# Attention: score maxima as contraction rows in place of selector products

**Trace summary.** How to read it: one execution, slowest core, us unless ns; L and a number is a source line. 1 busy time by engine, 2 the same in 40 slices (tenths; PEclk the granted TensorE clock), 3 DMA queues, 4 the chain that set the end, 5 groups by cost and what they waited for, 6 DMA issues and landing times. The chain is left out here.

```text
span 634.4 us, 12314 instructions
## 1 busy us (share of the span) xinstructions
PE 500.2 (79%) x4044; PEld 380.5 (60%) x4059; DVE 441.2 (70%) x865; ACT 255.8 (40%) x491; POOL 274.5 (43%) x289
## 2 busy tenths in 40 slices
PE   0524466389999999999998577959579899999946
PEld 0424464256667666767665355747458688888835
DVE  7899967773859595866846266985548577677744
ACT  1312243216272644536263355627625344434431
POOL 2298975726354353425351222321025455555420
PEclk9855776888999999999999979969769899999988
DMA  7200002111120202021120062227542122222239
GB/s 156 76 1 1 0 0 80 29 39 42 27 68 1 68 0 66 0 66 34 33 66 1 1 194 82 66 67 252 166 154 74 55 72 77 80 74 74 58 111 329
DMA packets 29501, 45.02 MB, mean 71 GB/s; under 512 B 4960, under 2 KB 21088, under 8 KB 28960
## 3 DMA queue, kind: packets, MB, share of 16 engines
q1 hardware_dynamic: 23536, 28.00, 15.9%
q0 software_dynamic: 4464, 14.42, 6.8%
q10 hardware_dynamic: 1472, 2.23, 1.1%
HBM read 26.94 MB, written 9.31 MB: 57 GB/s over the span
## 5 line engine op out<-in xcount | busy, mean ns | idle before, releaser
L804 DVE TENSOR_REDUCE at_cm<-psum 128x2 f32<-128x512 f32 (+1 forms) x96 | 60.4, 684 | 48.6 <-remote 47.6
L693 POOL TENSOR_SCALAR_AFFINE_SELECT at_pt<-at_pt 128x512 f32<-128x512 f32 x64 | 43.1, 684 | 59.1 <-ACT at_pt L728 56.9
L728 ACT ACTIVATE at_pt<-psum 128x512 f32<-128x512 f32 x96 | 56.0, 602 | 20.1 <-PE psum L1015 17.3
L1826 POOL DMA_INDIRECT y_scratch<-ex_y,place_i x39 | 38.5, 988 | 51.1 <-DVE ex_y L1979 51.1
L1820 POOL DMA_INDIRECT spare<-x_scratch,fetch_i x37 | 35.9, 971 | 55.4 <-PE ex_ps L1842 45.7
L1869 PE MATMUL ex_ps<-w_all,ex_h_hi 128*128 x156 | 59.4, 414 | 0.4 <-issue 0.4
L472 PE MATMUL psum<-s_a_re,s_zc 128*32 128x64 f32 x512 | 25.4, 297 | 40.2 <-DVE s_a_re L337 29.2
L676 POOL TENSOR_TENSOR at_m<-at_qk,at_rope 128x256 f32<-128x256 f32 x32 | 33.3, 1060 | 54.5 <-DVE at_qk L812 54.5
L1852 PE MATMUL ex_ps<-w_all,ex_x_hi 128*128 x156 | 52.1, 417 | 3.8 <-issue 3.1
L1917 ACT CAST ex_h_hi<-ex_ps 128x512 fp32r<-128x512 f32 x39 | 22.9, 588 | 75.1 <-PE ex_ps L1859 75.1
L1964 DVE TENSOR_TENSOR ex_hb<-ex_ps,shared_place 128x512 f32<-128x512 f32 x39 | 27.0, 692 | 31.9 <-PE ex_ps L1859 16.2
(11 more groups left out here) (293 smaller groups left out, 1446.4 us busy)
## 6 DMA issues: line engine op xcount, KB each, us to landing
wst<-in_rw SPq DMA_DIRECT2D x16, 512.0 KB, 3.8
at_km<-at_ka SPq DMA_DIRECT2D x32, 128.0 KB, 2.6
at_qm<-at_qc SPq DMA_DIRECT2D x32, 128.0 KB, 2.5
x_scratch<-shared_place POOLq DMA_DIRECT2D x4, 512.0 KB, 3.6
shared_place<-in_b_all POOLq DMA_DIRECT2D x1, 2048.0 KB, 7.9
shared_place<-y_scratch SPq DMA_DIRECT2D x8, 256.0 KB, 8.1
out<-h_all SPq DMA_DIRECT2D x8, 256.0 KB, 3.9
s_c_re<-in_x_t SPq DMA_DIRECT2D x2, 512.0 KB, 7.3
```

Source lines behind the costliest of these rows:

```text
L693: g.affine_select(out=d, in_=d, compare_op=ALU.is_ge, fill=0.0, base=0, pattern=[[0, 4], [1, P]], channel_multiplier=-1).then_inc(msk_g, 1)
L728: act.activation(pt[n % 2][:, c * 512:(c + 1) * 512], ps[:, SCORE + u % 4, :], ACT.Exp, scale=1.0 / math.sqrt(HS)).then_inc(ex_a, 1)
L804: v.tensor_reduce(dst, ps[:, SCORE + u % 4].rearrange("p (h k) -> p h k", h=4 if c == 0 else 2), AX_X, ALU.max).then_inc(mx_v, 1)
L1826: g.indirect_dma_start(out=y_dram, out_offset=bass.IndirectOffsetOnAxis(ap=place_i[:, i:i + 1], axis=0), in_=yo[i % 2][:], in_offset=None) ...
```

**Old kernel.**

| | before |
|---|---|
| median of 3 runs | 634.27 us (631.2 to 635.22) |
| profiled execution, its own time | 636.12 us |
| profiled execution, span | 634.4 us |
| PE busy | 500.2 us (79%) |
| DVE busy | 441.2 us (70%) |
| ACT busy | 255.8 us (40%) |
| POOL busy | 274.5 us (43%) |

**Computes.**

```python
h = S4D(x)                                        # (8, 256, 256)
q, k, v = split(layernorm(h) @ W_attn.T + b_attn) # 16 heads x 16
q, k = rope(q), rope(k)
scores = einsum('bhqd,bhkd->bhqk', q, k) / sqrt(16)
w = softmax(where(causal, scores, -inf))          # over the keys
h = h + einsum('bhqk,bhkd->bhqd', w, v) @ W_o.T + b_o
h = h + moe(layernorm(h))                         # 8 experts, top 2, one shared
```

**Modification.** The selector products and their constant go. The negated maxima, now in fp32, are turned and copied as before, and then eight small transfers (four on SyncE's queue, four on ScalarE's) carry them into rows 16 (high part) and 17 (low part) of each head's block in a second query buffer `q2`; the same two rows of `kb` hold ones. `q2` is filled with the high query part by four further transfers a batch, and is cleared once per buffer by GpSimd. The low-key product reads `q2` in place of `qm`. The q/k/v product of the next batch's second token tile moves from ahead of the output product to behind the turning of the maxima.

```diff
-        selb = sb("at_select_b", [P, NH, P], BF16)
+        q2 = [sb(f"at_q2{i}", [P, NG, 4, SEQ], F32R) for i in range(2)]
-        cb = sb("at_cb", [P, NT, 2, NH], BF16)
-        cz = sb("at_cz", [P, SEQ], BF16)
+        cb = sb("at_cb", [P, NT, 2, NH])
+        cz = sb("at_cz", [2 * NH, SEQ], F32R)
...
+        def maximum_rows(eng, par, part):
+            for j in range(4):
+                eng.dma_start(q2[par][bass.ds(32 * j + HS + part, 1), :, j, :].bitcast(F32),
+                              cz[NH * part + j:NH * part + NH:4].bitcast(F32)).then_inc(max_in, 16)
...
 SyncE, step:
+                if back:
+                    sp.wait_ge(cz_a, b + 1)
+                    maximum_rows(sp, par, 0)
...
+                if isinstance(b, int):
+                    sp.wait_ge(masks_2, f + 1)
+                for j in range(4):
+                    rows = slice(32 * j, 32 * j + HS)
+                    sp.dma_start(q2[new][rows, :, j, :].bitcast(F32), qc[rows].bitcast(F32)).then_inc(q2_in, 16)
...
 GpSimd:
-            g.memset(st_kb[:, :, :, 1, :], 0.0).then_inc(prep, 1)
+            g.memset(st_kb[:, :, :, 1, 0:2], 1.0).then_inc(prep, 1)
+            g.memset(st_kb[:, :, :, 1, 2:], 0.0).then_inc(prep, 1)
...
                     if isinstance(b, int):
                         g.memset(qm[1 - par][:].bitcast(F32), 0.0).then_inc(masks, 1)
+                        g.memset(q2[1 - par][:].bitcast(F32), 0.0).then_inc(masks_2, 1)
...
 ScalarE, step:
-                    act.copy(cz[0:32, :], ps[0:32, PV_BANK, 0:P].bitcast(BF16)).then_inc(cz_a, 1)
+                    act.copy(cz[:], ps[0:2 * NH, PV_BANK, 0:SEQ]).then_inc(cz_a, 1)
+                    act.wait_ge(cz_a, b + 1)
+                    maximum_rows(act, par, 1)
                     exponentials(0)
...
 VectorE, step: behind the maxima, the output sum (tail) now comes ahead of qkv_out(1)
...
 TensorE, scores:
-                        for i, j in enumerate(heads_):
-                            pe.matmul(out[:, i * width:(i + 1) * width], selb[:, 4 * n + j, :],
-                                      cz[:, SEQ - width:SEQ], start=i == 0, stop=False, skip_group_check=True)
-                        pe.matmul(out, ka[par][:, n, keys], x, start=False, stop=False, skip_group_check=True)
-                        pe.matmul(out, kb[par][:, n, keys], x, start=False, stop=True,
-                                  skip_group_check=True).then_inc(sc_ps, 1)
+                        y = q2[par][:, n, 2 * c:2 * c + 2, :] if c < 2 else q2[par][:, n, :, P:SEQ]
+                        pe.matmul(out, ka[par][:, n, keys], x, start=True, stop=False)
+                        pe.matmul(out, kb[par][:, n, keys], y, start=False, stop=True).then_inc(sc_ps, 1)
...
 TensorE, step:
                     maxima(3)
-                if front:
-                    qkv(1)
                 if tail:
...
                     last.then_inc(cz_ps, 1)
+                if front:
+                    qkv(1)
+                if back:
                     pe.wait_ge(qm_in, 64 * b + 64)
-                if back:
-                    pe.wait_ge(cz_a, b + 1)
+                    pe.wait_ge(q2_in, 64 * b + 64)
+                    pe.wait_ge(max_in, 128 * b + 128)
                     scores(0)
```

More of the change, by code:

```diff
@@ L500, in wait_reuse, with attention_phase @@
         eng.wait_ge(semaphore, value)
-def attention_phase(nc, w_hi, w_lo, ps, b_qkv, b_o, rope, idn, ident_b, mask_b, select_b, h_all, stats2):
+def attention_phase(nc, w_hi, w_lo, ps, b_qkv, b_o, rope, idn, ident_b, mask_b, h_all, stats2):
     with ExitStack() as ctx:
@@ L576, in attention_phase @@
         qm_in = sem("at_qm_in")
+        q2_in = sem("at_q2_in")
+        masks_2 = sem("at_masks_2")
+        max_in = sem("at_max_in")
         km_in = sem("at_km_in")
@@ L630, in _ @@
             for dst, src in ((bq[:], b_qkv.unsqueeze(0).to_broadcast([P, 3 * DM])), (cs[:], rope), (idb[:], ident_b),
-                             (maskb[:], mask_b), (selb[:], select_b), (bo[:], b_o.unsqueeze(0).to_broadcast([P, DM]))):
+                             (maskb[:], mask_b), (bo[:], b_o.unsqueeze(0).to_broadcast([P, DM]))):
                 sp.dma_start(dst, src).then_inc(const_in, 16)
@@ L652, in _ @@
             g.memset(mhalf[:], -0.5).then_inc(prep, 1)
-            g.memset(cz[:], 0.0).then_inc(prep, 1)
-            g.memset(st_kb[:, :, :, 1, :], 0.0).then_inc(prep, 1)
+            g.memset(st_kb[:, :, :, 1, 0:2], 1.0).then_inc(prep, 1)
+            g.memset(st_kb[:, :, :, 1, 2:], 0.0).then_inc(prep, 1)
             for t in vx:
@@ L662, in _ @@
             g.memset(km[:].bitcast(F32), 0.0).then_inc(masks, 1)
-            g.wait_ge(const_in, 16 * 6)
+            g.wait_ge(const_in, 16 * 5)
             def step(b, par, front, back, tail):
@@ L809, in qkv_out @@
                     if isinstance(b, int):
-                        v.wait_ge(const_in, 16 * 6)
+                        v.wait_ge(const_in, 16 * 5)
                     v.wait_ge(qk_ps, NT * f + t + 1)
@@ L876, in step @@
                     v.wait_ge(mx_v, UNITS * b + UNITS)
-                    v.tensor_scalar(cb[:, :, 0, :], cm[:], -1.0, None, ALU.mult).then_inc(cb_v, 1)
+                    v.tensor_scalar(cb[:, :, 0, :].bitcast(F32R), cm[:], -1.0, None, ALU.mult).then_inc(cb_v, 1)
                     v.wait_ge(cb_v, 2 * b + 1)
-                    v.scalar_tensor_tensor(out=cb[:, :, 1, :], in0=cm[:], scalar=-1.0, in1=cb[:, :, 0, :],
+                    v.scalar_tensor_tensor(out=cb[:, :, 1, :].bitcast(F32R), in0=cm[:], scalar=-1.0, in1=cb[:, :, 0, :],
                                            op0=ALU.mult, op1=ALU.subtract).then_inc(cb_v, 1)
+                if tail:
+                    v.wait_ge(o_ps, z + 1)
+                    v.wait_ge(hb_g, z + 1)
+                    tok = h_all[:, bass.ds(NT * z, NT), :]
+                    v.tensor_tensor(tok, ps[:, WORK + 1, :].rearrange("p (t d) -> p t d", t=NT), tok,
+                                    ALU.add).then_inc(o_v, 1)
                 if front:
@@ L887, in step @@
                     variances(range(NT, TILES), range(VAR_FIRST, TILES))
[L888 to L893, removed]
                 if front:
@@ L941, in qkv @@
                     if isinstance(b, int):
-                        pe.wait_ge(const_in, 16 * 6)
+                        pe.wait_ge(const_in, 16 * 5)
                     pe.wait_ge(xhi_s, f + 1)
@@ L1008, in scores @@
                         x = qm[par][:, n, 2 * c:2 * c + 2, :] if c < 2 else qm[par][:, n, :, P:SEQ]
-                        heads_ = (2 * c, 2 * c + 1) if c < 2 else range(4)
-                        width = SEQ if c < 2 else P
-                        for i, j in enumerate(heads_):
-                            pe.matmul(out[:, i * width:(i + 1) * width], selb[:, 4 * n + j, :],
-                                      cz[:, SEQ - width:SEQ], start=i == 0, stop=False, skip_group_check=True)
-                        pe.matmul(out, ka[par][:, n, keys], x, start=False, stop=False, skip_group_check=True)
-                        pe.matmul(out, kb[par][:, n, keys], x, start=False, stop=True,
-                                  skip_group_check=True).then_inc(sc_ps, 1)
+                        y = q2[par][:, n, 2 * c:2 * c + 2, :] if c < 2 else q2[par][:, n, :, P:SEQ]
+                        pe.matmul(out, ka[par][:, n, keys], x, start=True, stop=False)
+                        pe.matmul(out, kb[par][:, n, keys], y, start=False, stop=True).then_inc(sc_ps, 1)
                 def weigh(s, vals, n):
@@ L1086, in step @@
                     for t in range(NT):
-                        last = pe.transpose(ps[0:32, PV_BANK, t * P // 2:(t + 1) * P // 2].bitcast(BF16),
-                                            cb[:, t].rearrange("p c h -> p (c h)"), idb[:])
+                        last = pe.transpose(ps[0:2 * NH, PV_BANK, t * P:(t + 1) * P],
+                                            cb[:, t].rearrange("p c h -> p (c h)"), idn[:])
                     last.then_inc(cz_ps, 1)
+                if front:
+                    qkv(1)
+                if back:
                     pe.wait_ge(qm_in, 64 * b + 64)
-                if back:
-                    pe.wait_ge(cz_a, b + 1)
+                    pe.wait_ge(q2_in, 64 * b + 64)
+                    pe.wait_ge(max_in, 128 * b + 128)
                     scores(0)
@@ L2002, in tower_kernel @@
 def tower_kernel(nc, x_t, a_real_t, a_imag_t, b_t, log_dt, w_qkv, b_qkv, w_o, b_o, router_w, router_b,
-                 sw1, sw2, sb1_t, sb2_t, rw1, rw2, b1_all, b2_all, rope, ident, ident_b, mask_b, select_b, tri_b,
+                 sw1, sw2, sb1_t, sb2_t, rw1, rw2, b1_all, b2_all, rope, ident, ident_b, mask_b, tri_b,
                  rank8, tile_no, lanes_h, pair_code, out):
@@ L2025, in tower_kernel @@
                           h_all)
-            attention_phase(nc, w_hi, w_lo, psum, b_qkv, b_o, rope, idn, ident_b, mask_b, select_b,
```

(6 more changed lines are left out.)

**Predicted.** TensorE was taken to set the pace in each batch's second half. 2.4 - 2.2 = +0.2 us a batch, 2 us in all, plus 2 us clearing, less 1 us constants: +3 us, 637 us, between 625 and 650 us.

**Outcome.** Run time went up by 4.9%.

The changed kernel took 665.96 us (median of four runs, 664.95 to 666.92) against 634.75 us before (median of four runs, one more than above), a ratio of 1.0491 with a 95% interval of 1.0451 to 1.053: slower. The profiled execution took 666.92 us with a span of 665.2 us, 30.8 us more than before. TensorE was busy for 485.5 us, 14.7 us less than before, and the kernel still got longer.

The account below looks back on a forecast made before the run.

Parts of the forecast that it names:

- the size of the transfer wait: Between the copy of the turned maxima and the first score product: eight transfers start the scores some 2.4 us later.
- The rival that the prediction named: Eight transfers land 4 us after the copy, not 2.5, or GpSimd's later rotation holds staging: 649 us; no separate chance.
- The selectors' worth: Score units on TensorE: 0.71 us falls to about 0.47, 2.9 us a batch, of which about 2.2 us kept.
- The moved q/k/v product: Ahead of the scores: moving it takes nothing off the path and delays the second rotation and ScalarE's staging; no size.
- Clearing the second query buffer: On GpSimd ahead of the first masks: adds an estimated 2 us once.
- The constants no longer loaded: Selector constants that need no loading any more: give back about 1 us.

**Why the prediction was wrong.**

The main cause of the slowdown is the issue and landing of eight small transfers, four on each of two queues, between ScalarE's copy of the score maxima and the first product of the scores. In the changed kernel TensorE starts on the scores 4.35 us behind the end of the copy, before it started 0.15 us behind it; without the transfers, all else as changed, the kernel took 644.8 us in place of 665.96 us, and with one transfer on each queue in place of four 645.97 us.

- **The step that failed: the size of the transfer wait.** The prediction took 2.52 us, the duration of a group of four transfers in the trace before, as the time until four had landed, and put the scores 2.4 us later. That duration is only their issue, one behind the other on the queue. In the changed kernel SyncE's four took 2.96 us to issue, and the product that waited for them started another 1.37 us after that. The Trainium skill, "Perfetto Trace Analysis", section "DMA Instruction — HWDGE (DVE, Sync)", says that the profiled slice of such an instruction leaves out the movement of the data; the trace agrees, with these 1.37 us. With one transfer a queue the scores started 2.12 us behind the copy, so the other three cost 2.2 us a batch. The rival that the prediction named, a landing after 4 us, was the true case; it was given 649 us because the other terms below were small or missing. The page before had the landing of those four as well, in the line below (KB each, median us from issue to landing): with 2.52 us for four issues the fourth begins about 1.9 us behind the first, and 2.5 us later it has landed, which gives an estimate of 4.4 us, though for larger transfers than those of the maxima.

```profile
at_qm<-at_qc SPq DMA_DIRECT2D x32, 128.0 KB, 2.5
```

- **What the prediction left out: the clock behind the wait.** TensorE stands still for about 2.7 us a batch. Behind that the granted clock fell to 0.50, the 1.2 GHz level, in some batches, and such a batch took 32.79 us in place of 31.26 us. With products that nothing reads put into the wait the clock stayed at 1.00 and the six middle ones of the eight batches took 184.9 us in place of 190.3 us. About 4 us of that are the clock, in three batches; 1.3 us are one transfer of keys that held TensorE for 2.48 us in the changed kernel's trace and 1.09 us with the filled wait.
- **The selectors' worth: the mechanism was right, the kept share was less.** A score unit (128 x 512 scores, twelve a batch) fell from 0.71 to 0.47 us, the 2.9 us a batch that were forecast. Of these the prediction counted 2.2 us as kept; the changed kernel kept about 1.5 us in a batch with the full clock. With the selectors deleted, the maxima not transferred and the product left in its place, a batch became 1.42 us shorter (27.24 against 28.66 us; 628.16 us in all, 0.9913 of before). The saving met new waits, as forecast: TensorE waited 0.77 us for the transfer of the next batch's keys, which follows ScalarE's key copies, and 0.39 us for GpSimd's masks.
- **The moved q/k/v product: right that it takes nothing off the path; its delay of the rotation was named, but the sum had no term for it.** Without the transfers the move is a cost: with the product moved the kernel took 644.8 us, with it in its place 628.16 us, or 2.0 us a batch (29.22 against 27.24 us). Beside the transfers it is a help, since it fills 1.7 us of the wait: putting it back gave 669.25 us, with the granted clock at 0.50 behind the wait in all eight batches.
- **Clearing the second query buffer: right in kind, too small.** The prediction gave it an estimate of 2 us once, where the trace before has clearings of the same size (128 x 4096) at 3.51 us. GpSimd clears it for 3.52 us ahead of the first masks, and TensorE waits 5.36 us for those. The first batch is 7.3 us longer than before, but the clearing is only a part of that: it is 4.5 us longer where neither transfers nor the moved product are in it, and 3.4 us with the transfers and the product in its place. The two lines of the changed kernel's timeline:

```profile
148.20 3.52 POOL L701 MEMSET at_q<- 128x4096 f32 x1
...
154.19 1.51 PE L1044 MATMUL psum<-at_pt,at_v 128*32 128x256 f32 x16 [5.36 <-POOL at_pt L711]
```

- **The constants no longer loaded: the 1 us of the prediction is not shown.** The first maxima are copied 3.3 us earlier in the changed kernel, but GpSimd's first instruction of the attention is as much earlier already (93.6 against 96.9 us). With only the q/k/v product put back, where the constants are gone as well, that instruction starts at 97.0 us and the first copy at 142.49 us, as before (142.52 us). What the traces show near the load is 0.3 us: the first q/k/v product waited 1.81 us before, last for a constant, and 1.49 us for VectorE behind the change.

In a batch with the full clock the sum is: 4.07 us for the wait, less 1.53 us in the scores, and 0.06 us more in the maxima: 2.60 us longer, where the prediction had 0.2 us. Of the 2.4 us between the two, 1.7 us are the wait and 0.7 us the smaller saving. In a batch with the clock at 0.50 it is 4.1 us.

**What to carry to other kernels.**

Before a broadcast or a selection that TensorE does for itself is replaced by transfers, count the transfers on each queue between producer and consumer: issue adds up one by one (about 0.65 to 0.75 us each here on SyncE's queue), and the landing of the last comes on top. The Trainium skill, "DMA: Bandwidth & Descriptors", section "Rules for kernel authors", advises to issue a transfer early, compute, and wait for it late; the trace agrees, since 1.7 us of q/k/v product hid most of one transfer a queue (0.43 us of wait left) and could not hide four (2.66 us left). Waiting late was not carried through here: the first product behind the wait reads none of what is waited for; what a later wait would give back was not tried. A product that is moved to fill one wait should be priced also where it comes from and for what hangs on its result.

**What the runs showed of the hardware.**

Standing still for the same 2.6 to 2.7 us, in six batches of the changed kernel, left TensorE's granted clock at 1.00 in three, at 0.50 in one, and in two let it fall within the 2 us of scores that followed (0.81 and 0.88 over them). With the q/k/v product back in its place TensorE stood still for 4.7 to 5.3 us, and the clock was at 0.50 behind that in all eight batches. From the end of the copy to the first score product, two transfers of 4 KB, one on each of two queues, took 2.12 us, and eight took 4.35 us: the issue on SyncE's queue grew from 0.65 to 2.96 us, which is as much as the whole grew (2.3 and 2.2 us).
